# Shift steps and mixed halves at other chunks of the counting loop of a graph network kernel

## The edit

Eight positions in `MIX_AFTER`, those of halves 12 to 14 and of halves 25 to 29, are moved to earlier chunks. The half that waits for the shift is number 10 instead of 12. VectorE's two later parts of the shift stand at its chunks 69 and 71 instead of 79 and 82, TensorE's two parts after its chunks 58 and 59 instead of 68 and 71. No operation is added or removed.

```diff
-    MIX_AFTER = (13, 18, 27, 30) + (35, 39, 44, 48, 53, 57, 61) + (66, 72, 76, 80, 84, 88, 92) + \
-                (97, 101, 106, 110, 115, 119, 123) + (128, 132, 136, 140, 144)
+    MIX_AFTER = (13, 18, 27, 30) + (35, 39, 44, 48, 53, 57, 61) + (66, 70, 75, 79, 84, 88, 92) + \
+                (97, 101, 106, 110, 115, 119, 123) + (127, 131, 135, 138, 142)
...
-    SHIFT_HALF = 12
-    SHIFT_AT = (56, 79, 82)
-    SHIFT_TURN, SHIFT_SPREAD = 68, 71
+    SHIFT_HALF = 10
+    SHIFT_AT = (56, 69, 71)
+    SHIFT_TURN, SHIFT_SPREAD = 58, 59
```

## The computation

```python
x, src, dst, edge_type_2 = _rec_inputs()           # x: 625 x 512; 20000 edges
# layer with relations (twice), basis: 30 x 512 x 512, att: 2 x 30
w = jnp.einsum('rb,bio->rio', att, basis)
...
# first layer
m = jax.nn.relu(x[src]) + EPS
z = m * t
zmax = jax.ops.segment_max(z, dst, num_segments=N)
e = jnp.exp(z - zmax[dst])
denom = jax.ops.segment_sum(e, dst, num_segments=N)
```

## The kernel as it stood

| | |
|---|---|
| median of 3 runs | 1803.92 us (1803.67 to 1804.39) |
| profiled execution, its own time | 1808.21 us |
| its span | 1806.2 us |
| PE busy in the span | 1677.1 us (93%) |
| DVE / ACT / POOL busy | 870.8 / 509.7 / 330.8 us |
| granted TensorE clock, mean | 0.941 |
| count matmuls, L463 | 222.4 us, 1570 of them |
| mixed halves, L455 | 64.1 us |

### Its profile

One profiled execution on the slowest core, in us unless ns is written; L12 is line 12 of the kernel. 1 busy time (PEld: TensorE's weight loads), 2 busy tenths in 40 slices (PEclk: granted clock), 3 DMA queues, 4 the chain that ended last, 5 costly groups with the idle time before them and its releaser, 6 DMA issues. The chain is left out here.

```text
span 1806.2 us, 21900 instructions
## 1 busy us (share of the span) xinstructions
PE 1677.1 (93%) x8752; PEld 1168.5 (65%) x8752; DVE 870.8 (48%) x1964; ACT 509.7 (28%) x890; POOL 330.8 (18%) x258
## 2 busy tenths in 40 slices
PE   8999997999999998998997999689999999997897
PEld 6766665745546447777775967478766555545784
DVE  7764677434374365642455154657331013375601
ACT  1220125434324413113462166132111111121320
POOL 0000003504215002323340235013300000222220
PEclk9999998999999998998998999769999899899899
DMA  6667775534003003303000100013021010302200
GB/s 225 218 249 256 294 276 203 172 140 146 1 1 118 1 0 105 135 0 112 1 2 27 68 1 2 0 47 123 1 71 75 0 59 0 88 0 99 93 1 29
DMA packets 44175, 155.35 MB, mean 86 GB/s; under 512 B 5894, under 2 KB 9290, under 8 KB 38716
## 3 DMA queue, kind: packets, MB, share of 16 engines
q1 hardware_dynamic: 42718, 152.44, 24.0%
q10 hardware_dynamic: 1356, 1.51, 0.4%
HBM read 141.87 MB, written 12.07 MB: 85 GB/s over the span
## 5 line engine op out<-in xcount | busy, mean ns | idle before, releaser
L463 PE MATMUL PS<-hot_src,hot_dst 128*125 128x447 bf16 (+5 forms) x1570 | 222.4, 301 | 5.8 <-DVE hot_src L282 5.8
L463 PEld LDWEIGHTS PS<-hot_src,hot_dst 128*125 128x125 bf16 x1570 | 181.3, 138 | 64.4 <-issue 22.3
L64 PE MATMUL PS<-part_w_high,part_x_high 128*128 128x512 f32 (+1 forms) x392 | 149.1, 380 | 4.3 <-DVE all_X L1418 2.3
L64 PE MATMUL PS<-part_w_low,part_x_high 128*128 128x512 f32 (+1 forms) x392 | 147.6, 376 | 0.0
L64 PE MATMUL PS<-part_w_high,part_x_low 128*128 128x512 f32 (+1 forms) x392 | 147.0, 375 | 0.0
L1499 POOL TENSOR_TENSOR part_w_low<-all_W,part_w_high 128x2048 fp32r<-128x2048 f32 x19 | 89.6, 4719 | 298.7 <-ACT part_w_high L1494 298.7
L64 PE MATMUL PS<-all_W,part_h_columns 128*125 128x512 f32 x240 | 105.2, 593 | 1.0 <-POOL part_h_columns L1022 1.0
L64 PE MATMUL PS<-all_W,part_hidden_columns 128*125 128x512 f32 x240 | 105.0, 592 | 0.0
L280 DVE TENSOR_SCALAR hot_dst<-iota,ids 128x625 bf16<-128x625 f16 x157 | 59.8, 381 | 60.6 <-PE PS L463 60.4
L64 PEld LDWEIGHTS PS<-part_w_high,part_x_high 128*128 128x128 f32 x392 | 75.2, 192 | 19.5 <-issue 3.2
L64 PE MATMUL PS<-relation_counts,part_gated 125*128 125x313 f32 x320 | 84.6, 426 | 0.0
(11 more groups left out here) (414 smaller groups left out, 3088.9 us busy)
## 6 DMA issues: line engine op xcount, KB each, us to landing
all_W<-in_basis SPq DMA_DIRECT2D x32, 2048.0 KB, 7.9
all_W<-in_L_gnn_mw SPq DMA_DIRECT2D x6, 2048.0 KB, 11.8
all_W<-in_L_ffn_W_exp SPq DMA_DIRECT2D x8, 1024.0 KB, 6.8
all_W<-in_L_ffn_experts SPq DMA_DIRECT2D x8, 1024.0 KB, 7.1
all_W<-in_lora_fc SPq DMA_DIRECT2D x8, 1024.0 KB, 9.4
mixed_dram<-all_W SPq DMA_DIRECT2D x2, 2048.0 KB, 16.7
all_W<-mixed_dram SPq DMA_DIRECT2D x2, 2048.0 KB, 9.1
late<-in_L_gnn_cw SPq DMA_DIRECT2D x3, 1024.0 KB, 5.2
```

Source lines behind the costliest of these rows:

```text
L64: last = pe.matmul(out, lhsT, rhs, start=(n == 0), stop=(n == len(pairs) - 1))
L463: return pe.matmul(PS[0:P, bank, at:at + end - first], hot_dst[:, slot, m * P:(m + 1) * P], hot_src[:, slot, first:end], start=(c == first ...
```

## On the chip

About level: a run takes 0.48% less time than it did.

The changed kernel takes 1794.57 us (median of 7 runs, 1791.58 to 1800.82), the kernel before 1803.92 us (median of 7, 1800.48 to 1808.33). The ratio is 0.9952 with a 95% interval of 0.9931 to 0.9973, that is 4.9 to 12.4 us less. The profiled execution took 1793.61 us, with a span of 1791.6 us and a mean granted clock of 0.951, against 1808.21, 1806.2 and 0.941 before.

A forecast was written before the change was run, and what follows sets the result against it. TensorE was taken to pace the counting stage, with VectorE and ScalarE handing over banks at its end. 6.1 - 1.9 + 3.0 = 7.2 us gained gave 1796.7 us, range 1793.5 to 1799.8 us.

The forecast's parts named there:

- the first wait of 4.57 us: Counting stage: half 12 waits for VectorE's two small shift operations behind a round's adds; said to go, gain about 6.1 us.
- 1.57 us of lower clock: Half 12 after its wait: it took 3.49 us where the next half took 1.92 us; said to go too.
- TensorE's own gain in the tail: End of the counting stage: half 30's wait of 4.29 us and slower run go, about 5 us for TensorE.
- 1.4 us for the first bank: Tail: TensorE now waits about 1.4 us for VectorE to free bank 0, taken off its 5 us.
- The sum for the stage: Counting stage: 6.1 us from the shift, less 1.9 us later tail start, plus 3.0 us shorter second pass: 7.2 us.
- The rival: Counting stage: basis transfers bind, halves wait, each wait lowers the clock; all 7 us return, about 1805 us (within 0.2%: 0.09).
- the clock's part: Counting stage: slower halves after waits, half 12 at 3.49 and half 30 at 2.93 us, each instead of 1.92 us.
- The second move: Tail: half 29 after chunk 142 puts ScalarE's copy ahead of seven bank copies; start 1.9 us later, second pass 3.0 us shorter.
- All later stages should simply start earlier: After the counting stage, the first 306 us: the stage's gain of 7.2 us carries through to the end.

## Afterwards

### Why the prediction was right, and what it missed

The main cause of the faster time is the shift, a short chain of steps between VectorE and TensorE. Its last step, two VectorE instructions of 0.15 us, on which a mixed half (16 matmuls of TensorE, L455) waits, stood in VectorE's order behind two adds of a counting round, 3.8 us each. With the chain's steps and the waiting half moved ahead of these adds, and nothing else changed, the work of the counting stage up to its tail came 6.4 us earlier in the trace (5.8 us when the earlier start of that execution is taken off), and the kernel took 1797.18 us against 1803.80. With only those two adds cut to almost nothing, and the shift left in its old place, the same instructions came 6.3 us earlier (6.1 us when the start is taken off). That the wait stood behind VectorE's order, and not behind the hand-over between engines, is thus shown from both sides. The other moves, of the halves other than number 29, brought nothing that can be seen: 5.82 us with them, 5.84 us without. "Tail" is here the end of the counting stage, in which VectorE and ScalarE empty seven banks in two passes.

Point by point:

- The prediction said that the first wait of 4.57 us and 1.57 us of lower clock go, about 6.1 us. Measured were 6.26 us in the changed kernel, from before the change acts to before the stage's tail. The mechanism and the size held. The Trainium skill (TensorE: Matmul & The Clock Gate, "Architectural detail: the array is 16× 32×32, not 1× 128×128") says that VectorE and ScalarE work strictly in order; the traces agree: the shift's last step came at 137.85 us, 5.8 us after TensorE's step before it had ended (131.70 + 0.38 us).
- In the tail, half 30 waited 4.29 us for ScalarE's copy of the mixed bank, which stood behind ScalarE's work on the seven banks. The prediction said that this wait goes when half 29 stands two chunks earlier. It went, also with half 29 moved alone, and came back in full (4.29 us) with half 29 put back.
- For the tail it said that moving half 29 ahead of the last chunk delays the start by 1.9 us, and that the second pass of VectorE and ScalarE becomes 3.0 us shorter without waits for TensorE: 1.1 us gained. The lead of 6.35 us was 4.35 us at the start of the second pass, 2.0 us less, and the pass took 12.69 us instead of 15.52, 2.8 us less; the tail was 0.84 us shorter. The reason given also held: with seven small adds of VectorE cut down in that tail, the tail was 3.2 us shorter still though TensorE's work was the same.
- TensorE's own gain in the tail was put at about 5 us, less 1.4 us for the first bank. The 1.4 us are right (1.45). The 5 us are too low: the wait of 4.29 us and 1.64 us of lower clock went, 5.9 us, since the 48 matmuls behind half 30 were slow too (7.25 against 6.62 us). The sum did not use this figure.
- The sum for the stage, 7.2 us, stands against 7.19 us in the pair of traces. That it agrees to a hundredth is luck: the trace of the changed kernel was already 0.09 us ahead where nothing had changed, and the wait of half 18 for its transfer differed by up to 0.8 us between executions, the price of the clock by up to 1.3 us.
- The rival, that the basis transfers would bind once TensorE no longer pauses and that each wait would lower the clock, did not come: the only wait for a transfer was 0.66 us in the changed kernel and 0.71 us before, ahead of the same half 18, and 0.25 to 1.09 us in the other kernels. The half took 1.92 us behind each of them, so these waits lowered no clock.
- The step that failed is the size of the clock's part, taken from one trace as if it were fixed. After the same 4.57 us of idle time half 12 and the 40 matmuls behind it lost 1.57 us in one execution and 2.72 us in another (3.64 - 1.92 and 6.59 - 5.59 us); after the same 4.29 us of idle time half 30 and the 48 matmuls behind it lost 1.64 and 1.62 us in two and 2.89 us in two others (2.93 + 7.25, 3.54 + 6.62 or 3.64 + 7.79 us, against 1.92 + 6.62). With half 29 put back into the changed kernel the next stage therefore started 2.21 us later, not 1.0. The second pass took 12.69 us in all three kernels with half 29 moved, and 15.51, 15.52 or twice 16.78 us in the four without. The second move is worth 0.8 to 2.1 us, depending on this.
- "All later stages should simply start earlier" held to about 800 us, at 7.1 to 7.3 us; beyond that the distance of the two traces went from 5.5 to 14.6 us. The kernel before alone ranged over 22 runs from 1798.04 us at a mean granted clock of 0.950 to 1810.51 us at 0.940, so this spread is there without any change. It is also why the measured gain, 9.35 us between the medians and 4.9 to 12.4 us by the interval, cannot be told from 7.2 us. Whether the later stages meet a better clock more often when they start 7 us earlier stays open.

### What to carry to other kernels

Where a tiny instruction of one engine releases another engine, look at what bulk work stands ahead of it in its own engine's order, and place it where that engine waits anyway: here four constants were worth 6 us. A wait that is removed is worth its length only as long as its engine sets the end. In the tail TensorE set it before: 1.25 us more of lower clock made the tail 1.25 us longer. But when TensorE lost 5.9 us of wait and lower clock the stage gained only 0.84 us, since VectorE's chain, started 2.0 us later, had become the end. For a change of half a per cent in a kernel with a wandering clock, compare the same instructions of two traces close behind the change, and only then the whole times.

### What the runs showed of the hardware

The gaps of 4.29 and 4.57 us on TensorE cost 1.6 to 2.9 us more than their length, and not always the same. Shorter ones cost nothing more: behind 0.66 us a half took its 1.92 us, and behind 1.45 us the 48 matmuls took 6.59 us where they took 6.62 without a gap. The windows of the kernel with the shift alone show the granted clock after its 4.29 us gap, with PE busy throughout (window, length, PE busy, granted clock, DMA share, GB/s):

```profile
278.00:280.00 2.00, 2.00 (x12) 0.50 0.03 8
280.00:282.00 2.00, 2.00 (x15) 0.50 0.00 0
282.00:284.00 2.00, 2.00 (x13) 0.62 0.00 0
284.00:286.00 2.00, 2.00 (x12) 1.00 0.00 0
```

TensorE stays at the lower level, 1.2 of 2.4 GHz, until about 283 us although it works without a pause from 277.50 us. The clock had fallen within the gap: it was 0.85 from 276 to 277 us, while TensorE stood idle. In the kernel before the same gap ended at 283.93 us, and the clock, still 1.00 from 282 to 284 us, fell only after that (same columns):

```profile
284.00:286.00 2.00, 2.00 (x16) 0.68 0.04 8
...
288.00:290.00 2.00, 2.00 (x15) 0.97 0.00 0
```

So the price differs by where in relation to the gap the clock falls. The Trainium skill (TensorE: Matmul & The Clock Gate, "What's actually happening") says that the clock's monitor runs free of the kernel, so that the point of change varies with where it stands; the 1.64 and 2.89 us after equal gaps agree with that. A gap of 3.72 us did not always have the same effect either: in the changed kernel the first four transposes after it took 1.20 us, with half 29 moved alone 0.70 us.
